# Graph layer on one Trainium2 core: the edge attributes of a chunk arrive in four transfers by kind, each with its own semaphore, in place of one

## The chip, the core and the metric

The kernel runs on one core of one Trainium2 chip. The metric is the device time of one execution in microseconds (us). Five engines with their own instruction queues work side by side: TensorE (PE), VectorE (DVE), ScalarE (ACT), GpSimd (POOL) and SyncE (SP); they order themselves by semaphores. Transfers between the chip's memory and the on-chip buffers go through 16 DMA engines, which SP's queue (q1) and POOL's queue (q0) share.

## The reference, cut to what matters

```python
h = relu(layernorm(x))                      # x: 50000 nodes x 160
# per edge e: node row h[dst[e]] (64 scalars s, 32 vectors v), attributes (8 scalars es, 8 vectors ev)
out_s = (s x es) W1 + (v . ev) W2           # tensor product, 64 scalars
out_v = (s x ev) W3 + (v x es) W4           # 32 vectors
messages = [out_s, out_v] @ Wm + bm
agg = segment_sum(messages, src, 50000)     # 25000 edges
x + h + [h, agg] @ Wu + bu
```

The sum over edges is moved behind `Wu`: `out` first gets the part that needs no edges, and each edge's message, already multiplied by the lower half of `Wu`, is added to its row of `out` in memory.

## The kernel before, in words

**Node stage.** 49 groups of 1024 rows of `x` are loaded, normalised, stored as `h_rows`, multiplied and stored to `out`.

**Edge stage.** 49 chunks of 512 edges (`CHUNK`), padded to 25088. For chunk `k`:

- SP runs `edge_load(k)` (L190): it loads the chunk's source indices, the same 2 KB row to all 128 partitions (`src_row`, L194), then the attributes (`attr`, L197). `attr_t[k]` has 4 rows of 4096 floats in memory; a row is the four kinds (kind 0 the scalars, kinds 1 to 3 the three components of the vectors), each 2 x 512 floats. Partition `4m + r` receives row `r`, so that each row is read 32 times: 128 rows of 16 KB, 2 MB in one transfer. The buffer has two slots, `k % 2`. Before the transfer SP waits until all seven products of chunk `k - 2` are done (`product >= 7 * (k - 1)`, L196).
- POOL runs `gather` (L643) six chunks ahead (`NXG`): four indirect transfers that fetch 128 node rows of 640 bytes each.
- PE transposes the gathered rows (L298), ACT copies them out (L473), and PE spreads them over partitions (L303, L324, L326) into PSUM banks.
- DVE makes the products (L616 to L632): `p_s` (kind 0), then `p_v` 0, 1 and 2 (kind 0 together with kind 1, 2 or 3), with an addition behind `p_v` 1 and `p_v` 2, then `p_y` (kinds 1 to 3). Each of the seven raises `product` by one. DVE waits for the chunk's attributes once, before `p_s` (L607).
- PE sums the products with the weights (`sums`, L340 to L348), ACT copies the sums, PE forms the messages (L358, L360) and merges edges with equal source (L369), ACT copies the result to `msg` (L485; three slots, `NMSG`) and computes the rows to add to (`row_i`, L503).
- POOL runs `scatter` (L649): four indirect transfers, each adding 128 rows of 640 bytes to `out`. Two of them are one half of a chunk. Before each half POOL waits until every transfer of the halves before has landed (`added`, L695), since rows may repeat:

```python
pool.wait_ge(added, 16 * (2 + TPC * k + 2 * half))
scatter(k, 2 * half)
scatter(k, 2 * half + 1)
```

Behind each half stand two gathers of chunk `k + 6` in POOL's queue. ACT's copy into `msg` (L484) waits until the scatters of three chunks before have landed; behind that wait stand ACT's further copies, on which PE and then DVE depend.

The order on each engine is written out by hand. PE runs the back half of chunk `k - 1` between the steps of the front half of chunk `k`.

Of the kernel before, what the change touches and what calls it, by code (L numbers as in the profile page):

```python
# [7 lines left out]
MUL0, MUL1, MB = 64, 32, 8  # L8
# [19 lines left out]
CHUNK = TPC * P  # L28
# [8 lines left out]
STEPS = 7  # L37
# [12 lines left out]
def gnn_program(nc, x, dst_cols, src_cols, src_rows, attr_t, w1, w2, w3, w4, wm_bm_t, wu_top_blocks,  # L50
# [5 lines left out]
    def sb(name, shape, dt=f32):  # L56
        return ctx.enter_context(nc.sbuf_tensor(name, shape, dt))

    def sem(name):
        return ctx.enter_context(nc.semaphore(name))  # L60

    with ctx:
# [27 lines left out]
        def ring_slot(n):  # L90
# [24 lines left out]
        attr = sb("attr", [P, 2, 4, 2, CHUNK])  # L115
# [21 lines left out]
            sem(n) for n in ("h_ready", "hT_full", "hT_ready", "out_full", "y_ready"))  # L137

        src_in = [sem(f"src_in{s}") for s in range(2)]
        attr_in = [sem(f"attr_in{s}") for s in range(2)]  # L140
        xg_in = [sem(f"xg_in{s}") for s in range(NXG)]
        t_full, t_ready, s_fill, v_fill, y_fill, product = (
            sem(n) for n in ("t_full", "t_ready", "s_fill", "v_fill", "y_fill", "product"))
# [6 lines left out]
        def halves(k):  # L150
            return 2 * (k % 2), 2 - 2 * (k % 2)
# [5 lines left out]
        def rows_of(dram, g):  # L157
            return dram[g * GROUP:(g + 1) * GROUP, :].rearrange("(p r) d -> p r d", r=RPP)

        def tail_of(dram, p0, p1):  # L160
            return dram[TB + p0 * RPP:TB + p1 * RPP, :].rearrange("(p r) d -> p r d", r=RPP)

        def arrivals(g, slots):
            return 16 * (g // slots + 1) + (16 if g == NG - 1 else 0)
# [4 lines left out]
        @block.sync  # L169
        def _(sp):  # L170
            node_loads = [(ident[:], eye), (wut, wu_top_blocks)]
            edge_loads = [
                (deltas[:], delta), (sel[:], select), (place[:], places), (spare_row[:], spare),
                (w1_raw[:], w1), (w2_raw[:], w2), (w3_raw[:], w3), (w4_raw[:], w4),
                (wmT_a[:], wm_bm_t[0:P, :]), (wmT_b[:], wm_bm_t[P:D, :]),
                (wub_a[:], wu_bot[0:P, :]), (wub_b[:], wu_bot[P:D, :]),
            ]
            assert len(node_loads) == N_W and len(edge_loads) == N_W2
            sp.dma_start(ring[0], rows_of(x, 0)).then_inc(x_in[0], 16)
            sp.dma_start(bu_all[:], bu.partition_broadcast(P)).then_inc(bu_in, 16)  # L180
            for dst, src in node_loads:
                sp.dma_start(dst, src).then_inc(w_in, 16)
            for g in range(1, AHEAD):
                sp.dma_start(ring[g], rows_of(x, g)).then_inc(x_in[g], 16)
            for dst, src in edge_loads:
                sp.dma_start(dst, src).then_inc(w_in2, 16)
            sp.dma_start(dst_all[:], dst_cols).then_inc(idx_in, 16)
            sp.dma_start(src_all[:], src_cols).then_inc(idx_in, 16)

            def edge_load(k):  # L190
                s = k % 2
                if k >= 2:
                    sp.wait_ge(apart_ready, k - 1)
                sp.dma_start(src_row[:, s], src_rows[k].partition_broadcast(P)).then_inc(src_in[s], 16)  # L194
                if k >= 2:
                    sp.wait_ge(product, STEPS * (k - 1))  # L196
                sp.dma_start(attr[:, s].rearrange("p k j e -> p (k j e)"),  # L197
                             attr_t[k].unsqueeze(0).broadcast_to([MUL1, 4, 8 * CHUNK])).then_inc(attr_in[s], 16)

            def node_load(g):  # L200
                n = g % RING
                if g >= RING:
                    sp.wait_ge(y_out[n], 16 * (g // RING))
                if g < NG - 1:
                    sp.dma_start(ring[n], rows_of(x, g)).then_inc(x_in[n], 16)
                else:
                    sp.dma_start(ring[n][0:TAIL_A], tail_of(x, 0, TAIL_A)).then_inc(x_in[n], 16)
                    sp.dma_start(ring[n][TAIL_A:TAIL_P], tail_of(x, TAIL_A, TAIL_P)).then_inc(x_in[n], 16)

            def store(dram, g, tile, done):  # L210
                if g < NG - 1:
                    sp.dma_start(rows_of(dram, g), tile).then_inc(done, 16)
                else:
                    sp.dma_start(tail_of(dram, 0, TAIL_A), tile[0:TAIL_A]).then_inc(done, 16)
                    sp.dma_start(tail_of(dram, TAIL_A, TAIL_P), tile[TAIL_A:TAIL_P]).then_inc(done, 16)

            def store_h(g):
                sp.wait_ge(h_ready, 2 * g + 2)
                store(h_rows, g, hn[:, g % HS].rearrange("p h (r d) -> p (h r) d", d=D), h_out[g % HS])

            def store_y(g):
                sp.wait_ge(y_ready, 4 * g + 4)
                store(out, g, ring[g % RING], y_out[g % RING])

            for g in range(NG):
                store_h(g)
                if g + AHEAD < NG:
                    node_load(g + AHEAD)
                if g >= 1:
                    store_y(g - 1)  # L230
            edge_load(0)
            store_y(NG - 1)
            edge_load(1)
            for k in range(2, NC):
                edge_load(k)
            sp.wait_ge(added, 16 * (2 + TPC * NC))
# [3 lines left out]
        def _(pe):  # L240
# [72 lines left out]
            def fill_v01(k):  # L313
                _, far = halves(k)
                if k >= 1:
                    pe.wait_ge(product, STEPS * k)
                spread(far, k, 2)
                spread(far + 1, k, 3).then_inc(v_fill, 1)
# [209 lines left out]
        def _(dve):  # L528
# [67 lines left out]
            def last_in(n):  # L596
                return (NG - 1 - n) // RING * RING + n

            def stored(lo, hi):
                for n in range(lo // (RPP * D), min(HELD, -(-hi // (RPP * D)))):  # L600
                    dve.wait_ge(y_out[n], arrivals(last_in(n), RING))

            for k in range(NC):
                s = k % 2
                if k < NC:
                    near, far = halves(k)
                    dve.wait_ge(attr_in[s], 16 * (k // 2 + 1))  # L607
                    dve.wait_ge(s_fill, k + 1)
                    if k >= 2:
                        dve.wait_ge(sums_full, k - 1)  # L610
                    elif k == 1:
                        for n in range(HELD, RING):
                            dve.wait_ge(y_out[n], arrivals(last_in(n), RING))
                    else:
                        stored(0, PS)
                    nc.vector.tensor_tensor(p_s[s], psum[:, near:near + 2].unsqueeze(2).broadcast_to([P, 2, 2, CHUNK]),  # L616
                                            attr[:, s, 0].unsqueeze(1).broadcast_to([P, 2, 2, CHUNK]),
                                            ALU.mult).then_inc(product, 1)
                if k < NC:
                    for i in range(3):  # L620
                        dve.wait_ge(v_fill, 2 * k + 1 + i // 2)
                        if k == 0:
                            stored(AT_V + i * PV, AT_V + i * PV + PV)
                        nc.vector.tensor_tensor(p_v[s][:, i], bank[far + i % 2].unsqueeze(1).unsqueeze(1).broadcast_to([P, 2, 2, CHUNK]),  # L624
                                                attr[:, s, 0:2 + i:1 + i], ALU.mult).then_inc(product, 1)
                        if i >= 1:
                            dve.wait_ge(product, STEPS * k + 1 + 2 * i)
                            nc.vector.tensor_tensor(p_v[s][:, 0, 1], p_v[s][:, 0, 1], p_v[s][:, i, 1], ALU.add).then_inc(product, 1)  # L628
                    dve.wait_ge(y_fill, k + 1)
                    if k == 0:  # L630
                        stored(AT_Y, PROD)
                    nc.vector.tensor_tensor(p_y[s], psum[:, near:near + 2].unsqueeze(2).broadcast_to([P, 2, 3, CHUNK]),  # L632
                                            attr[:, s, 1:4].rearrange("p k u e -> p u k e"), ALU.mult).then_inc(product, 1)
# [128 lines left out]
```

## Time and profile before

| | us |
|---|---|
| median of 3 runs | 1104.93 |
| lowest, highest run | 1101.74, 1117.17 |
| profiled execution | 1112.69 |
| its span, first to last instruction | 1110.9 |
| PE, DVE, ACT, POOL busy | 1015.7, 929.5, 666.1, 741.9 |

The node stage runs to about 300 us, the edge stage from there to the end. The profiled execution has 1.8 us around its span, and it is 7.8 us above the median. Busy time of PE is modelled and counts matmuls that stream behind each other; busy time of POOL is that of writing the descriptors of its transfers, not of the transfers. A transfer's landing is the time from the start of its issuing instruction until its semaphore is complete.

### The profile page before, as it was taken

How to read it: one execution, taken by the hardware profiler on the slowest of the kernel's cores; microseconds unless marked ns; L12 is line 12 of the kernel's file. 1: busy time of each engine (PE TensorE's matmuls, PEld its weight loads, DVE VectorE, ACT ScalarE, POOL GpSimd, SP SyncE). 2: the span in 40 equal slices, each digit the busy share in tenths (PEclk: the TensorE clock that was granted, in tenths of full speed). 3: DMA queues.
4: the chain of work that ended last, by engine and by line, in shares of the span. 5: the costliest groups of instructions: out<-in, count | busy, mean ns of one | idle time of the engine just before them, and what ended most of it. 6: DMA issues, size and time to landing. Idle time of an engine off the chain costs nothing.

```text
span 1110.9 us, 19236 instructions
## 1 busy us (share of the span) xinstructions
PE 1015.7 (91%) x7080; PEld 667.0 (60%) x7080; DVE 929.5 (84%) x1390; ACT 666.1 (60%) x1581; POOL 741.9 (67%) x741
## 2 busy tenths in 40 slices
PE   4999999999769999999999999997799999999940
PEld 3899999999725555555555555554455455545530
DVE  6677777777479999999999999997699999999910
ACT  4888888888524566565655566536366555555530
POOL 3677777777763777777557577556577677767554
PEclk9999999999959999999999999999899999999985
DMA  8799999998764777777666677665656766667432
GB/s 302 265 359 352 350 356 353 351 353 299 268 241 138 206 215 219 215 205 203 188 188 194 197 214 218 206 197 131 196 137 214 216 191 182 184 212 215 107 30 24
DMA packets 75257, 246.81 MB, mean 222 GB/s; under 512 B 11038, under 2 KB 40574, under 8 KB 68892
## 3 DMA queue, kind: packets, MB, share of 16 engines
q1 hardware_dynamic: 37436, 213.28, 51.5%
q0 software_dynamic: 37728, 32.30, 19.4%
q8 instruction: 57, 0.93, 0.4%
q14 instruction: 36, 0.29, 0.1%
HBM read 165.32 MB, written 80.22 MB: 221 GB/s over the span
## 4 chain that ended last, share of the span: by engine, by line
PE 51%; DMA 23%; POOL 17%; issue 7%; DVE 1%; ACT 0%; SPq 0%; POOLq 0%; DVEq 0%; ACTq 0%
DMA out<-msg,row_i 21%; PE psum L259 19%; POOL out L649 13%; PE psum L340 9%; PE psum L247 5%; PE psum L303 4%; PE psum L369 4%; POOL xg L643 3%; PE psum L324 2%; PE psum L298 2%; PE psum L358 2%; PE psum L360 2%; PE psum L326 2%; DMA attr<-attr_t 1%; DMA prod<-x 1%
## 5 line engine op out<-in xcount | busy, mean ns | idle before, releaser
L649 POOL DMA_INDIRECT out<-msg,row_i x196 | 325.1, 1659 | 207.9 <-DMA out<-msg,row_i 145.2
L624 DVE TENSOR_TENSOR prod<-psum,attr 128x2048 f32<-128x2048 f32 x147 | 331.8, 2284 | 15.9 <-PE psum L324 9.3
L340 PE MATMUL psum<-prod,w_sb 128*32 128x512 f32 x1176 | 263.8, 598 | 1.6 <-DVE prod L632 1.6
L643 POOL DMA_INDIRECT xg<-h_rows,dst_all x196 | 213.5, 1089 | 61.0 <-issue 59.4
L259 PE MATMUL psum<-prod 128*128 128x160 f32 x1568 | 234.8, 303 | 2.0 <-DVE prod L546 2.0
L259 PEld LDWEIGHTS psum<-prod 128*128 128x128 f32 x1568 | 217.6, 191 | 6.6 <-DVE prod L546 2.4
L410 ACT ACTIVATE prod<-prod,nbias,rstd 128x160 f32<-128x160 f32 x392 | 171.6, 511 | 35.0 <-POOL nbias L670 35.0
L340 PEld LDWEIGHTS psum<-prod,w_sb 128*32 128x32 f32 x1176 | 64.6, 110 | 187.0 <-issue 178.4
L632 DVE TENSOR_TENSOR prod<-psum,attr 128x3072 f32<-128x3072 f32 x49 | 164.1, 3349 | 0.0
L573 DVE TENSOR_TENSOR prod<-psum,prod 128x320 f32<-128x320 f32 x196 | 86.2, 478 | 77.8 <-POOL prod L677 66.0
L677 POOL TENSOR_TENSOR prod<-prod,bu_all 128x1280 f32<-128x1280 f32 x49 | 142.5, 2909 | 6.0 <-ACT prod L410 6.0
L485 ACT ACTIVATE msg<-psum 128x324 f32<-128x324 f32 x98 | 40.7, 440 | 156.0 <-DMA out<-msg,row_i 90.8
L616 DVE TENSOR_TENSOR prod<-psum,attr 128x2048 f32<-128x2048 f32 x49 | 111.8, 2281 | 24.9 <-issue 24.9
L369 PEld LDWEIGHTS psum<-raw_msg,equal 128*128 128x128 f32 x784 | 106.6, 190 | 35.7 <-issue 35.7
L628 DVE TENSOR_TENSOR prod<-prod 128x1024 f32<-128x1024 f32 x98 | 120.2, 1227 | 3.4
L303 PE MATMUL psum<-hgT,sel 32*128 32x512 f32 x392 | 112.2, 660 | 2.4 <-DVE prod L632 2.4
L369 PE MATMUL psum<-raw_msg,equal 128*128 128x162 f32 (+1 forms) x784 | 110.6, 289 | 0.0
L473 ACT ACTIVATE hgT<-psum 128x512 f32<-128x512 f32 x98 | 53.7, 595 | 85.1 <-PE psum L298 85.1
L326 PE MATMUL psum<-hgT,w_sb 64*128 64x512 f32 x196 | 98.9, 625 | 0.0
L553 DVE BATCH_NORM_STATS2 bst<-prod 128x6 f32<-128x160 f32 x392 | 91.2, 305 | 5.7 <-DMA prod<-x 5.7
L345 PE MATMUL psum<-prod,deltas 128*32 128x512 f32 x392 | 95.3, 608 | 0.0
L345 PE MATMUL psum<-prod,w_sb 128*32 128x512 f32 x392 | 92.7, 594 | 0.0
(69 smaller groups left out, 1490.2 us busy)
## 6 DMA issues: line engine op xcount, KB each, us to landing
attr<-attr_t SPq DMA_DIRECT2D x49, 2048.0 KB, 9.6
prod<-x SPq DMA_DIRECT2D x48, 640.0 KB, 5.9
h_rows<-prod SPq DMA_DIRECT2D x48, 640.0 KB, 3.9
out<-prod SPq DMA_DIRECT2D x48, 640.0 KB, 5.0
src_row<-src_rows SPq DMA_DIRECT2D x49, 256.0 KB, 5.4
xg<-h_rows,dst_all POOLq DMA_INDIRECT x196, 4.8
out<-msg,row_i POOLq DMA_INDIRECT x196, 4.2
prod<-wu_top_blocks SPq DMA_DIRECT2D x1, 640.0 KB, 7.2
```

Source lines behind the costliest of these rows:

```text
L259: last = nc.tensor.matmul(o[:, pair * D:pair * D + D], hT[:, half, (r + u) * P:(r + u) * P + P], wut[:, 2 * r + u], start=(pair == 0 and u ...
L303: return nc.tensor.matmul(bank[o], sel[rows, 0], hgT[rows, k % 2, 0], start=True, stop=True)
L326: mm = nc.tensor.matmul(bank[near + u], w3_sb[:, u], hgT[0:MUL0, k % 2, 0], start=True, stop=True)
L340: nc.tensor.matmul(bank[4][32 * h:32 * h + 32, :], w[:, 32 * h:32 * h + 32], p, start=(m == 0), stop=(m == 5))
L345: nc.tensor.matmul(bank[4][rows, :], w, p, start=(m == 0), stop=(m == 3))
L369: mm = nc.tensor.matmul(bank[6 + half][:, v * W + c:v * W + W], equal[:, k % 2, 2 * half + u, v * P:v * P + P], raw_msg[:, 2 * half + u, c:W],
L410: last = nc.scalar.activation(hn[:, q, half, at:at + D], ring[g % RING][:, t], ACT.Relu, bias=nbias[:, s, t:t + 1], scale=rstd[:, s, 0, t: ...
L624: nc.vector.tensor_tensor(p_v[s][:, i], bank[far + i % 2].unsqueeze(1).unsqueeze(1).broadcast_to([P, 2, 2, CHUNK]), attr[:, s, 0:2 + i:1 + ...
L632: nc.vector.tensor_tensor(p_y[s], psum[:, near:near + 2].unsqueeze(2).broadcast_to([P, 2, 3, CHUNK]), attr[:, s, 1:4].rearrange("p k u e - ...
L643: nc.gpsimd.indirect_dma_start(out=xg[:, k % NXG, t], out_offset=None, in_=h_rows, in_offset=bass.IndirectOffsetOnAxis(ap=dst_all[:, TPC * ...
L649: nc.gpsimd.indirect_dma_start(out=out, out_offset=bass.IndirectOffsetOnAxis(ap=row_i[:, k % NMSG, t:t + 1], axis=0), in_=msg[:, k % NMSG, ...
L677: nc.gpsimd.tensor_tensor(ring[g % RING], ring[g % RING], bu_all[:].unsqueeze(1).broadcast_to([P, RPP, D]), ALU.add).then_inc(xb_ready, 1)
```

## The change

```diff
-        attr_in = [sem(f"attr_in{s}") for s in range(2)]
+        attr_in = [[sem(f"attr_in{s}_{kind}") for kind in range(4)] for s in range(2)]
...
-                if k >= 2:
-                    sp.wait_ge(product, STEPS * (k - 1))
-                sp.dma_start(attr[:, s].rearrange("p k j e -> p (k j e)"),
-                             attr_t[k].unsqueeze(0).broadcast_to([MUL1, 4, 8 * CHUNK])).then_inc(attr_in[s], 16)
+                for kind in range(4):
+                    if k >= 2:
+                        sp.wait_ge(product, STEPS * (k - 2) + (5, 7)[min(kind, 1)])
+                    sp.dma_start(attr[:, s, kind].rearrange("p j e -> p (j e)"),
+                                 attr_t[k, :, 2 * CHUNK * kind:2 * CHUNK * (kind + 1)].unsqueeze(0).broadcast_to([MUL1, 4, 2 * CHUNK])
+                                 ).then_inc(attr_in[s][kind], 16)
...
-                    dve.wait_ge(attr_in[s], 16 * (k // 2 + 1))
+                    dve.wait_ge(attr_in[s][0], 16 * (k // 2 + 1))
...
                         dve.wait_ge(v_fill, 2 * k + 1 + i // 2)
+                        dve.wait_ge(attr_in[s][1 + i], 16 * (k // 2 + 1))
```

One transfer of 128 rows of 16 KB becomes four of 128 rows of 4 KB, 512 KB each. The transfer of kind 0 may start when five products of chunk `k - 2` are done (`p_v` 2 is the fifth), those of kinds 1 to 3 when all seven are done, as before. DVE waits for kind 0 before `p_s` and for kind `1 + i` before `p_v` `i`.

## Rows read from the trace of the kernel before

**Rows 1.** The page's first line.

```profile
span 1110.9 us, 19236 instructions
```

**Rows 2.** Busy time of DVE in three stretches, each from `p_s` to `p_s`.

```profile
312.40:432.56 120.16, 116.83 (x56) 0.93 0.63 187
432.56:726.76 294.20, 292.07 (x141) 1.00 0.69 202
726.76:1045.77 319.01, 293.33 (x141) 0.98 0.67 189
```

**Rows 3.** Waits from 610 to 1062 us: total, times, longest.

```profile
POOL out L649 <- DMA out<-msg,row_i: 90.8, 33, 6.6
ACT msg L485 <- DMA out<-msg,row_i: 90.0, 21, 10.9
```

**Rows 4.** Timeline of POOL in one chunk: start, duration, idle before and its releaser.

```profile
435.87 1.63 POOL L649 DMA_INDIRECT out<-msg,row_i  x1 [0.50 <-ACT row_i L503]
437.80 1.58 POOL L649 DMA_INDIRECT out<-msg,row_i  x1 [0.30 <-issue]
444.06 1.63 POOL L649 DMA_INDIRECT out<-msg,row_i  x1 [1.41 <-DMA out<-msg,row_i]
450.57 1.63 POOL L649 DMA_INDIRECT out<-msg,row_i  x1 [0.40 <-ACT row_i L503]
```

**Rows 5.** Timeline of SP's queue in the same chunk.

```profile
432.67 0.55 SPq L197 DMA_DIRECT2D attr<-attr_t  x1
437.21 0.33 SPq L194 DMA_DIRECT2D src_row<-src_rows  x1
```

**Rows 6.** Landing of scatters by line: issued 435.9 and 437.8, then 621.4 and 623.3; last 20.

```profile
DMA to landing us min/median/max: 6.0/6.4/6.8
...
L649 POOL DMA_INDIRECT out<-msg,row_i x2: 1584/1606/1627, 621.4 to 623.3; - x2
DMA to landing us min/median/max: 3.5/6.8/10.0
...
DMA to landing us min/median/max: 3.3/3.4/4.0
```

**Rows 7.** SP's queue at the chunk of 623 us.

```profile
623.90 0.55 SPq L197 DMA_DIRECT2D attr<-attr_t  x1
```

**Rows 8.** DMA queues from 308.5 to 313 us: packets, MB, share.

```profile
q1 hardware_dynamic: 118, 1.77, 91.8%
q0 software_dynamic: 102, 0.19, 11.2%
```

**Rows 9.** DMA queues from 440.5 to 442.5 us.

```profile
q0 software_dynamic: 243, 0.19, 53.9%
q1 hardware_dynamic: 140, 0.35, 48.5%
```

**Rows 10.** Scatters by line from 741 to 1062 us.

```profile
L649 POOL DMA_INDIRECT out<-msg,row_i x83: 1550/1584/2547, 740.7 to 1062.0; - x83
```

**Rows 11.** Attributes from 340 to 1062 us, landing; and the page's load of `x`.

```profile
DMA to landing us min/median/max: 8.1/9.5/10.5
...
prod<-x SPq DMA_DIRECT2D x48, 640.0 KB, 5.9
```

**Rows 12.** Timeline of DVE: the first `p_s`, and a steady chunk.

```profile
312.40 2.29 DVE L616 TENSOR_TENSOR prod<-psum,attr 128x2048 f32<-128x2048 f32 x1 [12.89 <-issue]
...
440.53 2.29 DVE L624 TENSOR_TENSOR prod<-psum,attr 128x2048 f32<-128x2048 f32 x1
```

**Rows 13.** Timeline of the end: last products, last rows, last scatters.

```profile
1057.21 3.35 DVE L632 TENSOR_TENSOR prod<-psum,attr 128x3072 f32<-128x3072 f32 x1
...
1073.03 1.22 ACT L503 ACTIVATE row_i<-again,src_f,to_spare 128x1 int32<-128x1 f32 x4
...
1096.58 1.55 POOL L649 DMA_INDIRECT out<-msg,row_i  x1 [0.30 <-issue]
1102.15 1.55 POOL L649 DMA_INDIRECT out<-msg,row_i  x1 [0.30 <-issue]
```

## The prediction, made before the changed kernel was run

> **What bounds the kernel now.** I read the span [rows 1], then DVE by stretches of the edge stage [rows 2]. From 432.56 to 726.76 us DVE makes exactly 20 chunks in 294.20 us, 14.71 us each, busy 292.07 of it: products back to back, and DVE is the bound. The next 20 chunks take 319.01 us for nearly the same busy time, 293.33. So something else cost 24.81 us, in the second half only. The waits name it [rows 3]: POOL waited 90.8 us for its own scatters to land before the next half, and ACT 90.0 us for a slot of `msg`, which is the same chain three chunks later. What is to be seen is a second chain beside DVE's, whose links are one half each: two scatters issued, landing, next half.
>
> The timeline of one good chunk [rows 4] shows how tight it is. The first half starts at 435.87 when ACT's rows are ready, the second at 444.06 when the first has landed, the next chunk at 450.57, again on ACT with 0.40 us idle. The chain needs almost all of the 14.71 us. In a half the second scatter starts 1.93 us behind the first, so a chunk costs twice 1.93 us plus two landings, and the landings may sum to 14.71 - 3.86 = 10.85 us before the chain falls behind DVE. Later it did: 83 scatters from 741 to 1062 us [rows 10] are 20.75 chunks in 321 us, 15.47 us each.
>
> What sets a landing is the attribute transfer. SP issued it at 432.67 [rows 5]; the scatters of 435.87 and 437.80 took 6.0 and 6.8 us [rows 6]. At 621.4 the scatter landed in 3.5 us; the next, at 623.3, stood 0.6 us ahead of the attributes of 623.90 [rows 7] and took 10.0 us [rows 6]. With no attributes left the last 20 take 3.4 us, 4.0 at most. So 2 MB of attributes in the same 16 engines add 2.5 to 6.6 us to a scatter they meet.
>
> The count of records says why. From 308.5 to 313 us, attributes (1.77 MB in 118 records, 15 KB each) and gathers (102 records, 0.19 MB) share the engines: almost one record of one queue for one of the other, while the first holds 91.8% of the time [rows 8]. A record of 16 KB costs 0.918 x 4.5 us x 16 / 118 = 0.56 us (records cut by the window make this low), and a scatter, 128 rows over 16 engines, is eight records per engine: eight turns are 4.5 us, inside the 2.5 to 6.6 measured. Where q1 carries the 2 KB rows of `src_row`, 140 of its records go with 243 of q0, at 0.485 x 2 x 16 / 140 = 0.11 us each [rows 9].
>
> **The change, part by part.**
>
> *Records of 4 KB.* Bytes are the same. Per turn a small record waits for a quarter as much: between 0.56 / 4 = 0.14 us (by bytes) and the 0.11 us of a 2 KB record and twice that, 0.22 us. Eight turns are 1.1 to 1.8 us in place of 4.5, an estimate from rows 8 and 9. I take 1.4. Then a scatter that meets attributes lands in 3.4 + 1.4 = 4.8 us, and even if both halves of every chunk meet them the landings sum to 9.6, under 10.85. At the bad end nothing changes: up to 10.0 us.
>
> *Kind 0 leaves earlier.* Its wait ends with `p_v` 2, at 440.53 + 2.29 = 442.82 [rows 12], not with `p_y`; the next transfer in the old form went 14.71 us behind 432.67, at 447.38. So 512 KB move 4.6 us forward, and 1.5 MB stay behind. The half that suffered (435.87) meets a quarter less; the free one (444.06) now meets 512 KB. That transfer's data take a quarter of the landing of the whole beyond the first delay, at most 9.5 / 4 = 2.4 us [rows 11], and the second scatter of that half starts 3.2 us behind the issue. Little is added: 0 to 2.4 us.
>
> *The sum on the chain.* 3.86 + 4.8 + 4.8 = 13.5 us with both halves hit, against 14.71. DVE bounds all 49 chunks, and a disturbance like that of 623.3 is worked off at over 1 us per chunk. Gone is the 24.81 us of the second stretch.
>
> *The end.* Today DVE's last `p_y` ends at 1060.56, the last rows are ready at 1074.25, but the last scatter goes only at 1102.15 [rows 13], as the chain is chunks behind. With the chain caught up: rows at 1074.25, 0.4 us of start [rows 4], 1.9 us to the second scatter, and one half period, 1102.15 - 1096.58 = 5.57 us, to the last: 1082.1. Chunk 47 is in the way by about 1 us: its first half starts 450.57 - 432.67 = 17.9 us after its products, that is 3.2 us after those of chunk 48, and needs about two halves (12 us) where the rows of 48 need 13.7 + 0.4. So 1083.1 in place of 1102.15, **19.0 us** less.
>
> *SP.* Three more issues of 0.55 us, 1.65 us per chunk [rows 5]. Behind the two waits in SP's queue stands only `src_row` of the next chunk, which goes 4.5 us behind the attributes because it waits for ACT; kinds 1 to 3 are out in 1.65 us. Cost 0; if the cover failed `src_row` would slip 1.65 us, and ACT's squares with it.
>
> *DVE's three more waits per chunk.* They are read while the instruction before still runs. DVE idles 294.20 - 292.07 = 2.13 us in 20 chunks with all its present waits [rows 2], so I take 0, and at worst as much again, 5.2 us over 49 chunks. Attributes come late for none: kinds 1 to 3 go when `p_y` of chunk k - 2 ends and kind 1 is needed one chunk and a `p_s` later, 14.71 + 2.2 = 16.9 us; kind 3 some 6 us after that. Whole transfers landed in 10.5 us at most, and one by one, each at the 5.9 us of a load of `x` with rows of 5 KB [rows 11], three take 17.7 us with the deadline of the third at 22 or more.
>
> *The start.* The first `p_s` at 312.40 waits for gathered rows. Smaller records let these pass sooner. I take 0 and keep a gain of up to 3.1 us for the low end: what a scatter's eight turns lose, 4.5 - 1.4, for want of a row of a gather alone.
>
> Sum: 1112.69 - 24.81 - 19.0 = 1068.9, **1069 us**. The profiled execution is 7.8 us above the median because its chain lagged more; the sum ends at DVE's own pace, the same in every run, so I forecast 1069 against 1104.93, 3.3% faster.
>
> **The rivals.**
>
> *Nothing reaches the scatters (about 1105).* The alternation of rows 8 may hold per turn of a queue, and a turn of small records may carry several of them. Then four rows of 4 KB pass together, a turn stays 0.56 us, landings stay at 6 to 10 us, and both terms stay. For it: from 432.67 the scatter's delay looks as if the attributes came first as a block. Against it: 140 records of 2 KB let 243 of q0 through [rows 9]. The Trainium skill (DMA: Bandwidth & Descriptors, Queues, rings and completion order) states this rule: an engine round-robins between queues by packet, and a packet is typically 9 to 17 descriptors. Eight rows of a kind on one engine would be such a packet, and by it the change would be worth nothing, 1105 us. The trace agrees that turns alternate; that a turn holds many descriptors it doesn't show at 16 KB, where 118 records go with 102.
>
> *Half of it (about 1090).* Landings fall, but a lag once made is kept: half of 24.8 + 19.0 remains, 1112.7 - 21.9.
>
> *Slower: both halves are hit at the old price.* If 512 KB of kind 0 delay the second half as much as the whole did, by queueing ahead of the scatter's own descriptors, and kinds 1 to 3 still delay the first, both land in 6.4: 3.86 + 12.8 = 16.7 us per chunk. From the sum of 10.85 us on it decides. The first scatter goes at about 312.4 + 14.7 + 17.9 = 345 us, 49 chunks take 818, and 1110.9 - 1102.15 = 8.8 us follow the last: 1172 of span, 1174 of time. At landings that sum to 11.6, as in the bad stretch of before, it would be again 15.47 and no loss. Against it: the second scatter goes 3.2 us behind kind 0's issue.
>
> **How the numbers follow.** Forecast 0.58, its own range 1062 to 1079 (below, the start's 3.1 us and the rest of a tail that drains faster; above, DVE's 5.2 us and 5 us of lag at the end, one half period). Half 0.11, nothing 0.22, slower 0.08, and 0.01 for something slower that I can't name. The range runs from 1060 to 1107: it takes in all but the slower case and the tops of "nothing". Changes under 2% (22 us) can't be told apart here, the three runs differing by 15 us. Faster by over 2% is under 1082.8: 0.62, the forecast and 0.04 of the half cases. Same 0.29, nothing and the other 0.07; slower (over 1127) 0.09.
>
> **What would show it.** Right: `p_s` every 14.71 us to the last chunk; ACT no longer waits for scatters at the copy into `msg`; scatters land in under 5.5 us throughout; the first scatter of a chunk released by ACT's rows; the last scatter some 22 to 23 us behind the last product instead of 42. Wrong: landings of 6 us and more around the issue of kinds 1 to 3 (rival one), or in the second halves (the slower one), or DVE waiting for attributes.

## The result, and the profile after

The changed kernel takes 1073.72 us (median of 4 runs, 1067.99 to 1085.9) against 1111.05 us of the kernel before in the same runs: a ratio of 0.967, 95% interval 0.9568 to 0.9771. Times are medians of all runs, ratios are of the runs within 1.5% of a kernel's fastest. The profiled execution took 1070.89 us, 1069 had been forecast. The time is right. Of the two parts of the change, the smaller records were to give the gain and the early start to cost a little; the experiments show that the gain comes from the early start.

The first line of the page after, the answer to [rows 1]:

```profile
span 1069.1 us, 19528 instructions
```

DVE in three stretches of the edge stage, each from `p_s` to `p_s` (us, busy, instructions, clock of PE, DMA share, GB/s), as [rows 2]:

```profile
314.29:434.20 119.91, 116.98 (x57) 0.93 0.68 192
434.20:728.00 293.80, 291.62 (x140) 1.00 0.77 206
728.00:1022.40 294.40, 292.21 (x141) 1.00 0.76 201
```

The last stretch, 319.01 us before, takes 294.40, like the one ahead of it: 14.7 us per chunk to the end. The waits of the edge stage, 340 to 1062 us (total, times, longest), as [rows 3], whose window began later:

```profile
POOL out L652 <- ACT row_i L505: 61.7, 47, 19.5
...
POOL out L652 <- DMA out<-msg,row_i: 47.5, 43, 3.9
...
ACT msg L487 <- DMA out<-msg,row_i: 2.8, 3, 1.8
```

POOL waits for scatters 47.5 us where it had waited 90.8 in the shorter window (128.9 in this one), and ACT's copy into `msg` 2.8 where it had waited 90.0. POOL now mostly waits for ACT's rows: the scatter chain is no longer behind. One chunk of POOL's timeline and SP's issue of kind 0, as [rows 4, 5]:

```profile
437.32 1.63 POOL L652 DMA_INDIRECT out<-msg,row_i  x1 [0.50 <-ACT row_i L505]
439.26 1.58 POOL L652 DMA_INDIRECT out<-msg,row_i  x1 [0.30 <-issue]
...
444.89 2.16 POOL L652 DMA_INDIRECT out<-msg,row_i  x1 [0.78 <-DMA out<-msg,row_i]
...
452.04 1.63 POOL L652 DMA_INDIRECT out<-msg,row_i  x1 [0.51 <-ACT row_i L505]
```

```profile
444.32 0.54 SPq L198 DMA_DIRECT2D attr<-attr_t  x1
```

A half *takes* the time from its start to the start of the next half. The first half takes 444.89 - 437.32 = 7.57 us where it took 8.19. Kind 0 of a later chunk goes 0.6 us ahead of the second half, and that half still has landed when ACT's next rows are ready.

The end, as [rows 13]:

```profile
1033.87 3.35 DVE L635 TENSOR_TENSOR prod<-psum,attr 128x3072 f32<-128x3072 f32 x1
...
1051.37 1.22 ACT L505 ACTIVATE row_i<-again,src_f,to_spare 128x1 int32<-128x1 f32 x4
...
1060.35 1.55 POOL L652 DMA_INDIRECT out<-msg,row_i  x1 [0.30 <-issue]
```

The last scatter goes 23.1 us behind the last product, 41.6 before.

The 41.8 us of span are: 25.2 between the first `p_s` and that of chunk 48 (733.37 before, 708.13 after), 18.5 behind it (1110.87 - 1045.77 = 65.10, now 1069.07 - 1022.42 = 46.65), less 1.9 by which the first `p_s` came later.

### The profile page after: what moved, and what is told of

The parts are those of the page before. It is cut to its first block, busy times and chain, and to the rows that moved or that the text cites. A ratio compares the mean times of both kernels' runs of the same rounds, so it can differ in the third digit from the quotient of the medians.

```text
span 1069.1 us, 19528 instructions
## 1 busy us (share of the span) xinstructions
PE 1012.9 (95%) x7080; PEld 665.0 (62%) x7080; DVE 928.1 (87%) x1390; ACT 669.8 (63%) x1581; POOL 764.7 (72%) x741
## 4 chain that ended last, share of the span: by engine, by line
PE 93%; issue 2%; DVE 2%; DMA 1%; POOL 0%; ACT 0%; DVEq 0%; SPq 0%; POOLq 0%; ACTq 0%
PE psum L342 24%; PE psum L261 20%; PE psum L371 10%; PE psum L305 10%; PE psum L249 5%; PE psum L360 5%; PE psum L326 5%; PE psum L362 5%; PE psum L300 5%; PE psum L328 4%; DMA prod<-x 1%; DMA attr<-attr_t 1%; PE psum L347 1%; POOL out L652 0%; DVE prod L627 0%
## 5 line engine op out<-in xcount | busy, mean ns | idle before, releaser
L652 POOL DMA_INDIRECT out<-msg,row_i x196 | 340.1, 1735 | 141.5 <-ACT row_i L505 61.7
L646 POOL DMA_INDIRECT xg<-h_rows,dst_all x196 | 221.6, 1130 | 61.0 <-issue 59.4
L487 ACT ACTIVATE msg<-psum 128x324 f32<-128x324 f32 x98 | 43.2, 440 | 113.6 <-PE psum L371 110.8
```

The costliest lines, as they stand in the source:

```text
L646: nc.gpsimd.indirect_dma_start(out=xg[:, k % NXG, t], out_offset=None, in_=h_rows, in_offset=bass.IndirectOffsetOnAxis(ap=dst_all[:, TPC * ...
L652: nc.gpsimd.indirect_dma_start(out=out, out_offset=bass.IndirectOffsetOnAxis(ap=row_i[:, k % NMSG, t:t + 1], axis=0), in_=msg[:, k % NMSG, ...
```

## What falls out of step, read from the trace before

In what follows a half is *in step* if it starts about 3.2 us after a `p_y` ends (2.9 to 3.4 counted). In a chain that keeps pace this is a chunk's first half, and ACT's rows are just ready then; two of the 22 counted in the trace before are second halves of a chain that is late. The attributes of a chunk leave as a `p_y` ends. Two halves of the kernel before, which start 11.71 and 11.92 us behind a `p_y`, on POOL's timeline, each with the start of the next half, and SP's next attribute issues:

```profile
665.00 1.63 POOL L649 DMA_INDIRECT out<-msg,row_i  x1 [1.69 <-DMA out<-msg,row_i]
666.94 1.58 POOL L649 DMA_INDIRECT out<-msg,row_i  x1 [0.30 <-issue]
...
671.90 1.63 POOL L649 DMA_INDIRECT out<-msg,row_i  x1 [0.78 <-DMA out<-msg,row_i]
...
738.77 1.63 POOL L649 DMA_INDIRECT out<-msg,row_i  x1 [1.91 <-DMA out<-msg,row_i]
740.70 1.58 POOL L649 DMA_INDIRECT out<-msg,row_i  x1 [0.30 <-issue]
...
751.05 1.63 POOL L649 DMA_INDIRECT out<-msg,row_i  x1 [6.17 <-DMA out<-msg,row_i]
```

```profile
668.03 0.55 SPq L197 DMA_DIRECT2D attr<-attr_t  x1
...
741.58 0.55 SPq L197 DMA_DIRECT2D attr<-attr_t  x1
```

The second scatter of the first pair goes 1.09 us ahead of the attributes, and the half takes 6.90 us; that of the second pair goes 0.88 us ahead, and the half takes 12.28. There is an edge. All 15 halves of this trace that start 11.2 to 11.71 us behind a `p_y` take 6.4 to 7.7 us; of the seven that start at 11.9 to 12.2, five take 11.2 to 12.8. The other two (806.84 and 874.79 us) went 9.76 and 1.49 us ahead of the next attributes, as the product ahead of these came late. What decides is the lead of the second scatter over the attributes: all six halves of this trace with a lead under 0.9 us take 11.2 to 12.8 us, all 27 with one of 1.09 to 1.5 us at most 7.7. A second half starts that late when the first takes over some 8.7 us. So the size of one delay matters less than whether it pushes the next half over the edge.

How long a half in step takes goes with the end of the attributes. In the trace before, the last landing of these 22 halves comes 1.5 to 2.2 us behind the end of the last 16 KB record of the attributes ahead of them, and that end 9.1 us (median) behind the `p_y`. These ends are worked out from the DMA records of the traces.

## The experiments

Two theories. A is the prediction's: records of 4 KB let scatters pass sooner. B: the 512 KB of kind 0 that leave 4.6 us earlier are what counts. B stands beside A in the expectation of the first run; the later runs with an early kind were made to test it, after the first ones had spoken against A. In the group that begins with the early kind 0 below one of 13 runs of the kernel before took 1076.31 us, the others 1090.9 to 1116.72; there medians and ranges are compared.

**Kind 0 not early.**

```diff
-    sp.wait_ge(product, STEPS * (k - 2) + (5, 7)[min(kind, 1)])
+    sp.wait_ge(product, STEPS * (k - 1))
```

> As the changed kernel, but kind 0 waits for all seven products like the others: four transfers with rows of 4 KB, none early. Theory A (record size: a scatter waits one attribute record per turn): 1066 to 1080 us as the changed kernel, products every 14.71 us to the last chunk; the first half of a chunk meets all 2 MB and lands in 5 to 6 us, the second in 3.5. Theory B (the early 512 KB takes load off the first half, record size does little): the first half lands in 6.3 to 6.8 us again and the time goes back to 1095 to 1115 us.

Measured: 1135.97 us against 1107.12, ratio 1.0183 (1.0056 to 1.0309). A's gain does not come: rows of 4 KB alone make the kernel slower. It is slower than B had it, too (1095 to 1115). A chunk of it whose first half is in step, then SP's next attribute issue:

```profile
479.31 1.63 POOL L652 DMA_INDIRECT out<-msg,row_i  x1 [0.30 <-ACT row_i L505]
481.24 1.58 POOL L652 DMA_INDIRECT out<-msg,row_i  x1 [0.30 <-issue]
...
488.10 1.63 POOL L652 DMA_INDIRECT out<-msg,row_i  x1 [1.83 <-DMA out<-msg,row_i]
...
496.78 1.63 POOL L652 DMA_INDIRECT out<-msg,row_i  x1 [2.56 <-DMA out<-msg,row_i]
```

```profile
491.00 2.84 SPq L198 DMA_DIRECT2D attr<-attr_t  x4
```

The first half takes 8.79 us; the 13 halves in step have a median of 8.92, where the kernel before has 8.31 (22 of them). The attributes end 10.6 us behind the `p_y` (median of these 13), 1.4 us later than before. With a median over the 8.7 us, most first halves push the second over the edge. But the edge is softer: here the second scatter of the second half (490.04) goes 0.96 us ahead of the attributes, and the half takes 8.68 us, where one 0.88 us ahead took 12.28 before. The queues of this kernel in two windows of that chunk, 481 to 484.5 and 484.5 to 487.5 us (records, MB, share):

```profile
q1 hardware_dynamic: 282, 1.02, 85.7%
q0 software_dynamic: 99, 0.16, 14.5%
...
q0 software_dynamic: 359, 0.30, 54.2%
q1 hardware_dynamic: 218, 0.51, 46.3%
```

While the 4 KB records run, nearly three go for each record of q0; in the second window, where they thin out, more records of q0 go than of q1. The one-for-one of [rows 8] was read at 16 KB records among gathers, and didn't carry over.

**Two transfers by partitions, rows of 16 KB.**

```diff
-    sp.dma_start(attr[:, s].rearrange("p k j e -> p (k j e)"),
-                 attr_t[k].unsqueeze(0).broadcast_to([MUL1, 4, 8 * CHUNK])).then_inc(attr_in[s], 16)
+    for h in range(2):
+        sp.dma_start(attr[64 * h:64 * h + 64, s].rearrange("p k j e -> p (k j e)"),
+                     attr_t[k].unsqueeze(0).broadcast_to([MUL1 // 2, 4, 8 * CHUNK])).then_inc(attr_in[s][h], 16)
```

> As the kernel before, but the attributes come in two transfers of 1 MB by partitions (64 each), rows of 16 KB as before, same wait, a semaphore each. Theory A: records are as large as before, so 1095 to 1130 us, scatters that meet them land in 6 to 10 us, POOL waits over 100 us for scatters. Rival C (several smaller transfers, or several semaphores, are what helps): 1066 to 1085 us.

Measured: 1355.05 us, ratio 1.2252 (1.2144 to 1.2361). Slower than either theory has it, and no test of them: the first 1 MB to 64 partitions lands in 7.4 us and the second, issued 0.6 us behind it, in 11.7 (medians), while 2 MB to 128 landed in 9.5 [rows 11]. Something in a transfer to half the partitions is slow; what, was not tried.

**Two transfers by kinds, rows of 8 KB, same wait.**

```diff
+    for h in range(2):
+        sp.dma_start(attr[:, s].rearrange("p k j e -> p (k j) e")[:, 4 * h:4 * h + 4].rearrange("p c e -> p (c e)"),
+                     attr_t[k, :, 4 * CHUNK * h:4 * CHUNK * (h + 1)].unsqueeze(0).broadcast_to([MUL1, 4, 4 * CHUNK])
+                     ).then_inc(attr_in[s][h], 16)
```

> The same two transfers of 1 MB with the same wait, but split by kinds, rows of 8 KB. Theory A: eight turns cost about half of 4.5 us, so a scatter that meets them lands in 3.4 + 2.3 = 5.7 us (up to 6.5 with its own start), the two halves sum to under 10.85 us, and the time is 1066 to 1085 us. If only 4 KB is small enough (a turn of fixed length): 1095 us and more, like the run with rows of 16 KB. Rival C expects both two-transfer kernels to give the same time.

Measured: 1107.19 us against 1107.12, ratio 0.9974 (0.9908 to 1.0040), halves in step 8.27 us (median). Half the record, two semaphores: no effect on the time. Rival C falls, as the two kernels of two transfers differ by 248 us.

**Eight transfers, rows of 2 KB, same wait.** The edit as above with eight parts of `CHUNK` columns.

> Eight transfers of 256 KB by kind and half kind, rows of 2 KB, all behind the seven products. Theory A: scatters that meet them land in 4 to 5 us; DVE sets the pace already at 4 KB, so the time stays at 1064 to 1078 us. Rival D (issues and fixed cost per transfer tell): eight issues of 0.55 us are 4.4 us on SP, and if DVE waits for attributes at all it is here, 1080 us and more.

Measured: 1131.36 us, ratio 1.0206 (1.0113 to 1.0298); POOL waits 144.7 us for scatters, and DVE does not wait for attributes. A's gain does not come here either, and D's cause isn't seen. A half of it whose second scatter (801.75) goes 0.91 us ahead of the attributes:

```profile
799.82 1.63 POOL L652 DMA_INDIRECT out<-msg,row_i  x1 [1.88 <-DMA out<-msg,row_i]
...
807.69 1.63 POOL L652 DMA_INDIRECT out<-msg,row_i  x1 [1.76 <-DMA out<-msg,row_i]
```

```profile
802.66 5.80 SPq L198 DMA_DIRECT2D attr<-attr_t  x8
```

It takes 7.87 us. The four kernels with all attributes late, side by side (us; number of halves in brackets):

| rows | in step, median | second scatter 0.6 to 1.0 us ahead of the attributes | 0.1 to 0.3 us ahead |
|---|---|---|---|
| 16 KB (before) | 8.31 (22) | 11.2 to 12.8 (5) | 12.7 (1) |
| 8 KB | 8.27 (22) | 9.2 to 10.7 (3) | 11.4 to 12.2 (2) |
| 4 KB | 8.92 (13) | 8.7 to 9.1 (3) | 9.6 to 11.6 (6) |
| 2 KB | 9.25 (5) | 7.7 to 8.1 (3) | 8.5 to 9.6 (12) |

So A holds in part: a scatter just ahead of the attributes does come through sooner beside small rows. A half in step does not, and it is the one that decides whether the next goes over the edge. With more transfers the last bytes are also issued later (the fourth 1.9 us behind the first, the eighth 4.6); these runs don't part that from the size of the rows.

**Kind 0 early, the rest in one transfer with rows of 12 KB.**

```diff
-    for kind in range(4):
+    for part, (a, b, done) in enumerate(((0, 2, 5), (2, 8, 7))):   # columns a to b, in CHUNKs
         if k >= 2:
-            sp.wait_ge(product, STEPS * (k - 2) + (5, 7)[min(kind, 1)])
+            sp.wait_ge(product, STEPS * (k - 2) + done)
```

> The changed kernel with kinds 1 to 3 joined into one transfer with rows of 12 KB; kind 0 early with rows of 4 KB, as there. After the runs with no early kind, theory A (record size) is in doubt; theory B is that what counts is the 512 KB that leave 4.6 us earlier, so that the 1.5 MB end sooner and the second half of a chunk starts before the next attributes. B: 1064 to 1078 us, first halves of 6.6 to 7.5 us, products every 14.71 us to the end. A: with rows of 12 KB late the first halves take 8.2 us and more again, 1090 us and more.

Measured: 1070.16 us against 1104.38. All four runs (1069.71 to 1075.98) lie below all 13 of the kernel before, the fastest of those by 0.3 us only, and the ratio, which leans on that one run, leaves it unclear (0.9892, 0.9717 to 1.0068). By the medians B holds: large records late, and the gain is there in full. In-step first halves, 44 of them, have a median of 7.11 us. One of them, of 7.24:

```profile
436.38 1.63 POOL L653 DMA_INDIRECT out<-msg,row_i  x1 [0.49 <-ACT row_i L505]
438.31 1.58 POOL L653 DMA_INDIRECT out<-msg,row_i  x1 [0.30 <-issue]
...
443.62 2.49 POOL L653 DMA_INDIRECT out<-msg,row_i  x1 [0.43 <-DMA out<-msg,row_i]
```

**The same two transfers, kind 0 not early.** One number changed, `(0, 2, 5)` to `(0, 2, 7)`.

> The kernel of two transfers (kind 0 with rows of 4 KB, kinds 1 to 3 together with rows of 12 KB) with one number changed: kind 0 waits for all seven products, as the rest. Theory B (the early 512 KB are what counts): first halves of a chunk that is in step go back from 7.1 us to 8.2 us or more and the time to 1095 to 1125 us. Theory A, or the splitting itself: 1066 to 1080 us as with kind 0 early.

Measured: 1176.66 us (1134.69 to 1195.76) against 1108.52 (1092.1 to 1125.77). This pair is the cleanest: the same transfers and records, and 4.6 us of earlier start for a quarter of the bytes are worth 107 us by the medians. Beside it on the same chip the kernel with kind 0 early and one more wait at the start (below) took 1067.88 to 1070.63 us, so 64 us lie between the nearest runs. The direction is B's, the size is not: B had 1095 to 1125 us. A chunk that starts nearly in step and is out of it one half later:

```profile
364.62 1.62 POOL L653 DMA_INDIRECT out<-msg,row_i  x1 [0.60 <-ACT row_i L505]
...
373.77 1.63 POOL L653 DMA_INDIRECT out<-msg,row_i  x1 [2.44 <-DMA out<-msg,row_i]
...
386.09 1.63 POOL L653 DMA_INDIRECT out<-msg,row_i  x1 [6.21 <-DMA out<-msg,row_i]
```

```profile
361.34 1.18 SPq L198 DMA_DIRECT2D attr<-attr_t  x2
...
376.05 1.18 SPq L198 DMA_DIRECT2D attr<-attr_t  x2
```

The first half takes 9.15 us, the second goes over the edge and takes 12.32. The 12 halves in step have a median of 9.27 us, as long as with eight transfers, and the attributes end 10.1 us behind the `p_y`; why later than with two transfers of 1 MB (9.2) stays open.

**Half the dose.** As the kernel with rows of 12 KB, but `((0, 1, 5), (1, 8, 7))`, and DVE waits for both parts before `p_s`.

> Half the dose: 256 KB early (half of kind 0, rows of 2 KB), the rest in one transfer with rows of 14 KB behind all seven products. Theory B: the first half between the two kernels, 7.4 to 8.5 us where the kernel before has 8.2 to 9.2 and the changed one 7.1 to 8.0; a chunk falls out of step when a first half takes over some 8.8 us, so this one sits near that edge: 1068 to 1095 us, and a wider spread of runs than the full dose. Theory A: 1095 us and more.

Measured: 1078.53 us (10 runs, 1068.56 to 1090.83), in-step halves 7.58 us (median), up to 9.14: most of the gain, and a wider spread than any other kernel with early bytes, as expected near the edge.

**No attributes behind chunk 1.** The kernel before with `if k < 2:` ahead of the transfer; products use old attributes.

> The kernel before without the attributes of chunks 2 to 48: their transfers are left out and the products use those of chunks 0 and 1. If the attribute transfers are all that delays the scatters (A and B): halves of about 6.4 us wherever they start, scatters land in 3.5 us, DVE sets the pace to the end, 1062 to 1070 us. If the scatters delay themselves or by the gathers: more than 1080 us.

Measured: 1071.76 us (1069.58 to 1071.85), just above the range that was expected for it. What the attribute transfers cost this kernel is what the changed one has already regained. Its in-step halves take 7.11 us, not 6.4, with POOL waiting for nothing: it is the time of POOL's own instructions, two scatters and two gathers:

```profile
437.80 1.63 POOL L650 DMA_INDIRECT out<-msg,row_i  x1 [0.50 <-ACT row_i L504]
439.74 1.58 POOL L650 DMA_INDIRECT out<-msg,row_i  x1 [0.31 <-issue]
...
444.91 2.62 POOL L650 DMA_INDIRECT out<-msg,row_i  x1 [0.30 <-issue]
```

**Attributes at three times.** `((0, 2, 5), (2, 6, 7), (6, 8, 10))`.

> Attributes at three times in a chunk: kind 0 behind five products as in the changed kernel, kinds 1 and 2 in one transfer with rows of 8 KB behind seven, kind 3 behind the third product of the next chunk (6.8 us later), rows of 4 KB. Theory B: the first half meets 1 MB in place of 1.5, 6.4 to 7.2 us; POOL waits under 30 us for scatters over the edge stage where the changed kernel waits 47; DVE bounds already, so the time is that of the changed kernel or up to 5 us less, 1062 to 1074 us, with the smallest spread. If spreading instead hits the second half: over 1080 us.

Measured: 1069.30 us (1067.63 to 1072.82): the time as expected, the reason not. POOL waited 106.2 us for scatters, more than in the changed kernel, and chunks are not in step; but the delays stay small enough for DVE never to wait.

**Chunk 1's attributes behind the first gathers.** In the kernel with rows of 12 KB, `if k == 1: sp.wait_ge(xg_in[0], 16 * TPC)`.

> The kernel of two transfers with kind 0 early, and at the start the attributes of chunk 1 wait until the gathers of chunk 0 have landed. DVE is the bound from its first product on, so what the first product gains the end gains: DVE stood 13.2 us idle before it in the changed kernel, behind gathers that took 11.3 us beside 4 MB of attributes. If 2 MB less let them land 2 to 4 us sooner: 1064 to 1070 us, idle before the first product 9 to 11 us. If the first attributes alone hold them: no difference.

Measured: 1070.10 us. The first gathers took 308.95 - 297.31 = 11.6 us, as without the wait (309.54 - 297.81 = 11.7), though SP issued the attributes of chunk 1 only at 308.83. No difference: the attributes of chunk 1 do not hold them.

**The changed kernel again.**

> The changed kernel itself, beside the two others on the same chip: 1066 to 1086 us as in its first runs; if its rows of 4 KB late leave it nearer the edge (first halves of 7.4 us, up to 8.5) than rows of 12 KB do (7.1 us), it is 0 to 8 us above the kernel of two transfers and its runs spread more.

Measured: 1067.85 us (1066.86 to 1075.21), ratio 0.9709 (0.9606 to 0.9812). It does not differ by more than the runs spread from the kernel of two transfers beside it (1067.88 to 1070.63). None of the variants beats it clear of that spread.

## Why the prediction was right, and where it was wrong

- *The bound.* Right. Two chains, DVE's at 14.71 us per chunk and the scatters', which fell behind by 24.81 us and left a tail. Both terms came: 25.2 for 24.8, 18.5 for 19.0. Leaving the attributes out gives nearly the same time, 1071.76 us, which shows that their transfers were the cause of both.
- *Records of 4 KB.* Wrong where it counted, and it was the step that was to give the gain. "Eight turns are 1.1 to 1.8 us in place of 4.5 ... I take 1.4": with all four transfers behind seven products a half in step takes 8.92 us against 8.31, and the kernel is 1.8% slower. Only a scatter just ahead of the attributes gains (some 9 us for 12). The turns of [rows 8] were counted between gathers and attributes and carried over to scatters unmeasured.
- *Kind 0 leaves earlier.* Wrong in sign. It was priced at "0 to 2.4 us" of cost. It is the gain: 8.92 us with it late, 7.43 with it early (medians in step, 42 chunks), with rows of 12 KB 9.27 and 7.11. What is left to go behind `p_y` ends sooner: 8.5 and 7.8 us behind it (medians), where the whole ended at 10.6 and 10.1. That the early 512 KB cost the second half so little is seen in the times, its cause was not tried.
- *The time* was right in part by luck. 1069 is DVE's own pace, which any cure of the scatter chain reaches (leaving the attributes out does); that this change cures the chain was forecast from the part that, alone, made it worse.
- *The sum on the chain.* Its form, two landings against 10.85 us, missed the edge: landings are not independent, since a long first half moves the second onto the next attributes. It also left out POOL's gathers: without attributes a half in step still takes 7.11 us, not 1.9 + 3.4. And it took the two landings of its good chunk in the wrong order: the scatter of 435.87 took 6.8 us, that of 437.80 took 6.0.
- *A lag is worked off.* In the changed kernel this is right: a first half of 8.44 us at 555.01 is followed by 7.18, 7.15 and 6.65, and the chain is in step again at 584.43.
- *SP's issues, DVE's waits.* Right, both cost nothing: DVE waits for attributes in no chunk. *The start* gave no gain; gathers took 310.56 - 299.25 = 11.3 us, 10.6 before.
- *The signs.* `p_s` every 14.7 us, ACT's wait gone, first scatters released by ACT's rows (47 of 49) and the last scatter 23.1 us behind the last product came. "Under 5.5 us throughout" did not: the trace after gives no landings, but a second scatter goes 1.9 us into its half and the next half starts 0.3 us behind its landing, so that halves in step of 7.4 us (median) to 8.5 mean some 5.2 to 6.3, an estimate. The longest touch the sign of rival one, 6 us and more.
- *Rival one* was right that smaller records alone bring no gain and wrong on the time, for it too priced the early start at nothing. Its rule in the Trainium skill (DMA: Bandwidth & Descriptors, Queues, rings and completion order), turns by packets of typically 9 to 17 descriptors, is not decided here: 282 records to 99 is neither one for one nor a block. Nor does 1105 us follow from it, as eight rows of 4 KB would be a shorter turn than eight of 16 KB. *The slower rival* was not seen in the changed kernel.

Still open is what holds a scatter's records back until the attributes ahead of it end, the fetch of its descriptors or the turns themselves. That 4 KB late is worse than 8 KB late goes with attributes that end later, 10.6 us behind the `p_y` against 9.2; whether the later issue of the fourth transfer does that was not tried.

## What to carry to other kernels

Where two chains share the DMA engines, look at when the bytes leave relative to the other chain's links, and at the edge past which one delay causes the next, before the size of records. A transfer that waits for the last reader of a whole buffer can be cut by reader, and the part that is free early sent early; cutting it by kind without the earlier start gained nothing here and cost up to 6% (by the medians). Test a change of several parts one part at a time: here the right time came with the wrong part in mind.

## What was not expected of the hardware

- Four and eight transfers in place of one, issued at the same time, made the kernel 1.8% and 2.1% slower; two of 1 MB changed nothing, two of 0.5 and 1.5 MB cost 6% by the medians.
- Two transfers to 64 partitions each, with the same bytes and rows of the same size, cost 22.5%.
- In the two halves shown, a scatter issued 1.09 us ahead of a 2 MB transfer ends its half in 6.90 us, one issued 0.88 us ahead in 12.28. Beside rows of 2 KB one issued 0.91 us ahead ends it in 7.87.
